# Moving ScalarE's second expert pass ahead of the attention's exponential, in a fused attention and mixture-of-experts block

### Which function is being tuned?

```python
def _forward(x, ...):                      # attention on the normalised rows
    q = split_heads((x @ Wq + bq) @ Wq2 + bq2)      # k and v alike
    q = elu(q) + 1.0
    k = elu(k) + 1.0
    S = einsum('bhld,bhle->bhde', k, q)
    out = einsum('bhmd,bhde->bhme', v, S)
    qks = einsum('bhld,bhld->bhl', q, k) + EPS_QK
    out = (out / qks[..., None]) @ Wo + bo
    return layernorm(x + out) * gamma + beta

def _ffn(x):                               # on the normalised rows
    shared_out = swiglu(x, shared_w1, shared_w2)
    gates = softmax(x @ wg.T)
    w_topk, idx_topk = top_k(gates, 8)     # normalised to sum 1
    # up to 160 rows an expert, gathered into buf
    h = einsum('ech,efh->ecf', buf, expert_w1)
    x1, x2 = split(h, 2)
    out = einsum('ecf,ehf->ech', x1 * silu(x2), expert_w2)
    return shared_out + weighted scatter-add of out

x = x + _forward(xn, ...) + _ffn(xn)
```

### Which lines change?

In each group ScalarE's `silu` of expert 1 moves from behind the exponential and its two table loads to ahead of them, and `y_copy` of the former group's last expert to ahead of both. `pair_copy` now stands between the load of the exponential's table and the exponential. VectorE's `expert_mul` of expert 1 and `finish` go ahead of the attention's features, product and sum, and `expert_mul` of expert 2 ahead of `qk_inverse`. TensorE's, GpSimd's and the queues' orders are unchanged.

```diff
--- before.py
+++ after.py
@@ -694,15 +694,15 @@
             for g in range(NG):
                 attend = g + 1 < B
                 silu(('e', g, 0))
+                if g > 0:
+                    y_copy(g - 1, 3)
+                silu(('e', g, 1))
                 if attend:
                     load_exp()
-                if g > 0:
-                    y_copy(g - 1, 3)
+                pair_copy(g)
                 if attend:
                     exp_of(g + 1)
                     load_silu()
-                pair_copy(g)
-                silu(('e', g, 1))
                 if g > 0:
                     rest_copy(g - 1)
                 if attend:
@@ -1067,16 +1067,16 @@
                     queries_keys(a)
                 if g + 2 < NG:
                     table_hot(g + 2)
+                expert_mul(g, 1)
+                if g >= PAIR:
+                    finish(g - PAIR)
                 if a < B:
                     features(a)
                     qk_product(a)
                     qk_sum(a)
-                expert_mul(g, 1)
-                if g >= PAIR:
-                    finish(g - PAIR)
+                expert_mul(g, 2)
                 if a < B:
                     qk_inverse(a)
-                expert_mul(g, 2)
                 if a < B:
                     heads(a)
                 rest_same(g)
```

### What did one profiled run look like?

The page is one execution under the profiler, slowest core; times in us unless marked ns, Lnnn a source line. Parts: engine busy times, 40 slices in busy tenths (PEclk is TensorE's granted clock), DMA queues, the critical chain, the costliest instruction groups (busy, mean ns, idle before and its releaser), DMA issues.

```text
span 358.8 us, 8910 instructions
## 1 busy us (share of the span) xinstructions
PE 329.7 (92%) x2912; PEld 314.3 (88%) x2912; DVE 286.6 (80%) x1134; ACT 195.6 (55%) x433; POOL 258.9 (72%) x258
## 2 busy tenths in 40 slices
PE   8899677599999999999999999999989999998880
PEld 7889577599999999999999999989989999998880
DVE  3898996967788889898988888878969897653586
ACT  3789802537474756666574747465646656532210
POOL 5687666557778878888868788787878788787300
PEclk9999989989999999999999999999999999999995
DMA  7997732369878687877877787778768787843597
GB/s 210 387 360 238 175 82 56 130 196 350 209 180 205 160 212 209 192 200 164 228 177 211 164 212 175 184 175 209 203 162 209 179 203 165 234 80 35 121 358 241
DMA packets 57054, 70.29 MB, mean 196 GB/s; under 512 B 11952, under 2 KB 44976, under 8 KB 57008
## 3 DMA queue, kind: packets, MB, share of 16 engines
q1 hardware_dynamic: 39536, 55.55, 49.7%
q0 software_dynamic: 15360, 13.12, 23.1%
q10 hardware_dynamic: 2112, 1.05, 1.0%
HBM read 54.26 MB, written 15.43 MB: 194 GB/s over the span
## 4 chain that ended last, share of the span: by engine, by line
PE 62%; POOL 10%; DVE 9%; issue 9%; DMA 6%; ACT 3%; DVEq 0%; POOLq 0%
PE bank L1274 21%; PE bank L1284 9%; PE bank L1209 8%; PE bank L1218 6%; POOL acc L505 5%; DMA gath<-xng,idx_g 4%; POOL gath L486 3%; PE bank L1293 3%; PE bank L1319 2%; PE bank L1325 2%; PE bank L1356 2%; DMA acc<-ys,idx_r 2%; PE bank L1340 1%; PE bank L1154 1%; PE bank L1332 1%
## 5 line engine op out<-in xcount | busy, mean ns | idle before, releaser
L505 POOL DMA_INDIRECT acc<-ys,idx_g x64 | 103.0, 1609 | 29.8 <-issue 14.5
L1274 PE MATMUL bank<-xe,ew 128*128 128x160 f32 x768 | 117.7, 303 | 2.4 <-ACT xe L603 2.2
L1274 PEld LDWEIGHTS bank<-xe,ew 128*128 128x128 f32 x768 | 108.7, 192 | 3.7 <-ACT xe L603 2.4
L486 POOL DMA_INDIRECT gath<-xng,idx_g x80 | 81.0, 1013 | 27.5 <-issue 21.2
L576 ACT ACTIVATE si<-bank 128x480 f32<-128x480 f32 (+1 forms) x96 | 52.1, 543 | 65.5 <-PE bank L1274 37.7
L1284 PE MATMUL bank<-ew,ac 128*128 128x128 f32 x384 | 53.8, 276 | 1.9 <-DVE ac L765 1.5
L1284 PEld LDWEIGHTS bank<-ew,ac 128*128 128x128 f32 x384 | 49.9, 193 | 3.4 <-DVE ac L765 1.9
L1209 PE MATMUL bank<-xT,shw 128*128 128x128 f32 x384 | 50.1, 281 | 0.1
L765 DVE TENSOR_TENSOR ac<-si,bank 128x480 f32<-128x480 f32 x64 | 40.9, 639 | 9.9 <-ACT si L576 5.2
L1209 PEld LDWEIGHTS bank<-xT,shw 128*128 128x128 f32 x384 | 46.9, 196 | 0.5 <-ACT si L576 0.3
L1218 PE MATMUL bank<-shw,acs 128*128 128x128 f32 x192 | 27.7, 280 | 7.3 <-DVE acs L756 4.8
(11 more groups left out here) (156 smaller groups left out, 612.9 us busy)
## 6 DMA issues: line engine op xcount, KB each, us to landing
ew<-in_expert_w SPq DMA_DIRECT2D x64, 384.0 KB, 3.6
ew<-in_expert_w SPq DMA_DIRECT2D x64, 192.0 KB, 3.3
ew<-acc SPq DMA_DIRECT2D x8, 512.0 KB, 8.0
x_sb<-in_x SPq DMA_DIRECT2D x8, 256.0 KB, 6.3
xng<-xn SPq DMA_DIRECT2D x8, 256.0 KB, 4.6
acc<-zeros SPq DMA_DIRECT2D x4, 512.0 KB, 4.1
acc<-betas SPq DMA_DIRECT2D x4, 512.0 KB, 2.9
gath<-xng,idx_g POOLq DMA_INDIRECT x80, 3.6
```

The source lines that it names most:

```text
L486: pool.indirect_dma_start(out=gath[:, p, m, :], out_offset=None, in_=xng, in_offset=bass.IndirectOffsetOnAxis(ap=idx_g[:, g % 4, m:m + 1], ...
L505: pool.indirect_dma_start(out=acc[adds_to[g, m]], out_offset=bass.IndirectOffsetOnAxis(ap=idx, axis=0), in_=src, in_offset=None, compute_o ...
L1274: last = pe.matmul(h_view(n, half_ + 1, CAP)[:, c, :], ew[p][m][:, k * P:(k + 1) * P], xe[:, p, m, :], start=True, stop=True)
```

### How fast was the old version?

| what | value |
|---|---|
| median of 3 executions | 358.67 us (358.6 to 359.32) |
| the profiled execution's own time | 360.59 us |
| its span | 358.8 us |
| mean granted TensorE clock | 0.98 |
| busy, share of the span: TensorE | 329.7 us, 92% |
| VectorE | 286.6 us, 80% |
| GpSimd | 258.9 us, 72% |
| ScalarE | 195.6 us, 55% |
| ScalarE's sum copy (L621), first and last start, 16 of them | 91.1 and 332.0 us |

### What did the forecast say?

The prediction took TensorE to bound the loop: 15 groups x 0.65 us = 9.8 us of new waits, less about 2.5 us of gather waits, net about +7.3 us on 358.7 us, so 366.0 us, 8 in 10 between 361.5 and 369.5.

### Faster or slower?

The kernel now needs 1.4% more time.

The changed kernel took 364.13 us (median of 9 executions, 362.52 to 365.6), the kernel before 358.98 us (10 executions beside them, 357.75 to 360.44). The ratio is 1.0135, 95% interval 1.0109 to 1.0161: slower by 3.9 to 5.8 us. The profiled execution took 362.74 us, its span is 360.9 us.

The account below looks back on a forecast made before the run.

Parts of the forecast that it names:

- TensorE sets the pace in the loop and waits there for neither ScalarE nor VectorE, so the change can only add waits: Loop over groups: TensorE's rows run almost without a gap, about 16.4 us a group; only gathers hold it, 1.9 us.
- The output copy comes 1.6 us later and passes its slack of 1.0 us, so TensorE waits 0.65 us: ScalarE's copy of the first expert's output ends near 223.1 us; TensorE's next down projection starts 0.65 us late.
- VectorE's moved work is caught up before the next group: VectorE in each group: the moved work is made up before the next group's first product; no cost was put on it.
- Waits for gathers, about 2.5 us, are swallowed: TensorE's waits for GpSimd's gathers in the loop: its slower pace absorbs them, taking about 2.5 us off the loss.
- All fifteen groups with attention lose alike: Each of the fifteen groups with an attention part loses 0.65 us at TensorE's down projection, 9.8 us in all.
- The sum: Whole kernel: 9.8 us of new waits less about 2.5 us of gather waits, net about +7.3 us, giving 366.0 us.

### Why was the prediction right, and where its sum was not?

The main cause of the slower time is a wait of TensorE's in 14 of the 15 groups with attention. After the change ScalarE runs, without a gap, the second expert's SiLU pass, the exponential's table load, the pair copy, the exponential, SiLU's table load, the rest copy, the values copy and only then the copy that empties the bank of the first expert's output; TensorE's next down projection needs that bank. It starts 6.47 us after the second expert's up projection instead of 5.79 us, and a group takes 17.11 us where an undisturbed one took 16.36. With the rest copy and this output copy put ahead of SiLU's table load, and all else of the change kept, the distance is 5.79 us again and the kernel took 356.93 us, 0.6 to 1.7% less than the kernel before. A group then takes 16.70 us, not 16.36: two more copies, of the values and of the sum, still stand behind that load, and the weight loads that need them start 0.11 us after them; that they are the reason is read from the trace and was not tried. ScalarE's half of the change alone cost 1.17% (0.62 to 1.72), VectorE's half alone 0.06% (-0.26 to 0.38).

Point by point:

- *TensorE sets the pace in the loop and waits there for neither ScalarE nor VectorE, so the change can only add waits.* Right for all groups but the first. From the second group on the gathers were all that held TensorE up for long (3.8 us; beside them one wait of 0.18 us for weights).
- *The output copy comes 1.6 us later and passes its slack of 1.0 us, so TensorE waits 0.65 us.* Right: 0.68 us at the down projection. The group grows by 0.76 us, as the row of six matmuls behind the pause is also longer, 0.91 us instead of 0.83. Of the 0.68 us, 0.23 is a wait for the rest copy just ahead, which the prediction did not name.
- *VectorE's moved work is caught up before the next group.* Right for the full change, where the copy is later still: a group takes 17.11 us with VectorE's half and 17.12 without it. With VectorE's half alone it is not quite caught up: an undisturbed group takes 16.61 us instead of 16.36. The time stays the same, since the waits for gathers go and the mean group is 16.64 us in both.
- *Waits for gathers, about 2.5 us, are swallowed.* The mechanism was right, the size was not. It was read from TensorE's matmul queue alone (1.9 us in the row that it names, and 0.6 us at another line); the weight-load queue shows 3.8 us, and the pace of the groups gives 4.0 us (14 groups x 0.76 = 10.6 us of new waits, against 6.63 us measured from the second group to the last).
- *All fifteen groups with attention lose alike.* This is the step that failed. The first group gained 3.24 us. There VectorE, which was taken to hold nothing up, brings the exponential's input late: one small instruction of the former attention part (line 991) is shown as 4.38 us long, from 62.16 us, where it is 0.17 us long in a later group. So in the old order the exponential ran at 68.21 us and the pair copy, queued behind it and the table load, at 70.35 us; TensorE stood 2.21 us for it, although the rows to copy had long been there, and its next twelve matmuls ran at the 1.2 GHz level (3.33 us instead of 1.80). The new order has the pair copy ahead of the exponential. A new wait of 0.97 us for VectorE's product takes part of it back. With the change in the first group alone the kernel was 0.6 to 1.75% faster than before, with it in the other groups alone 1.8 to 2.8% slower.
- *The sum.* Forecast was 9.8 - 2.5 = 7.3 us and 366.0 us; the measured median is 364.13 us, inside the range of 361.5 to 369.5. With the terms as the traces have them it is 10.6 - 4.0 - 3.2 = 3.4 us. The medians differ by 5.15 us, with an interval of 3.9 to 5.8 us. About 1.75 us between the two is not settled. Single executions of the kernel before lie 2.7 us apart, and the traces that the terms are read from are not middling ones: the profiled execution before took 360.59 us, 1.6 more than its median, and the one after 362.74, 1.4 less. Of that difference 1.4 us is a stretch at the lower clock ahead of the groups, which came in some traces and not in others.

### What carries over to other kernels?

When an instruction is moved ahead in a queue with table loads, look at what now stands behind the loads: whatever frees a bank or a buffer for the busiest engine belongs in front of them, and copies that need no table can go there, as the rest copy and the output copy did here. Work out the slack of each such copy in one ordinary group, but look at the first and the last round of a loop as well; a change may lose in fourteen rounds and win back in one what four of them lose. And read TensorE's waits on both of its queues, since the weight loads may stand longer than the matmuls behind them.

### What did the runs show of the hardware?

In the first group TensorE stood 2.2 us for the pair copy in three of seven traces (the kernel before, VectorE's half alone, the change in groups 1 to 15 alone). In all three the granted clock was 0.50 in the stretch behind it, the level of 1.2 GHz, and twelve matmuls took 3.33, 3.29 and 3.52 us, against 1.79 to 1.80 us in the four traces without that wait, so the wait cost another 1.5 to 1.7 us. TensorE had already stood about 1.5 us shortly before, in all seven. With ScalarE's half alone it stood 1.75 us at this place, for VectorE's product, and the clock stayed at 1.00.

A pause of this length does not always cost the clock. At about 47.5 us, ahead of the groups, TensorE stood 2.18 to 2.19 us in all seven traces; in three the clock then fell to 0.50 (the kernel before, the two copies ahead, the change in the first group alone), in four it stayed at 1.00. What decides it no run here shows.

The pauses of the new order, under 0.7 us a group, cost nothing of the kind: the granted clock of the changed kernel was 1.00 from 80 to 316 us.

VectorE's small instruction at line 991 was shown as 4.37 or 4.38 us long before the first group, in all seven traces; what held it was not tried. A switch of ScalarE's table took 1.42 us from the end of one pass to the start of the next useful one, the first 0.10 us of the dummy activation in it.
